# Normalising an attention pair: eight VectorE products of 32 partitions in place of DMA copies and one product

## The diff under test

The DMAs, `r` and their semaphore are gone. VectorE multiplies 32 partitions x 256 columns at a time, with `rcp` read from the 32 partitions where it was made. The product stands one step behind the pair's `oo` (three before); the `oo` of even pairs comes two steps later; there are nine `p` buffers (eight before). ScalarE takes the reciprocals ahead of that step's exponentials, not behind them.

```diff
-NPB = 8
+NPB = 9
...
-PV_STEP = (6, 7)
+PV_STEP = (8, 7)
 PV_STEP_LAST = 6
-NORM_AFTER = 3
+NORM_AFTER = 1
...
-        rbuf = sb("r", [128, 512], F32)
...
             def sums(t, p):
                 n = 8 * t + p
                 lane.wait_ge("DE", n + 1)
-                lane.wait_ge("RB", 128 * n)
+                lane.wait_ge("NM", n)
...
+                if b in pv_at:
+                    sums(*pv_at[b])
                 if 0 <= t < NT and not paired:
                     exps(b, t, TILES[i])
                 elif paired and b % 2 == 0:
                     exps2(b, t, slot, TILES[i])
-                if b in pv_at:
-                    sums(*pv_at[b])
...
             def normalise(t, p):
                 n = 8 * t + p
-                lane.wait_ge("RB", 128 * n + 128)
+                lane.wait_ge("RC", n + 1)
                 lane.wait_ge("PV", n + 1)
                 if p == 0 and t >= 2:
                     lane.wait_ge("DN", done("P", t - 2, 3, 1))
-                dve.tensor_tensor(out=ofm[t % 2][:, 512 * p:512 * (p + 1)], in0=oo[:, :], in1=rbuf[:, :], op=ALU.mult
-                                  ).then_inc(sems["NM"], 1)
+                for r0 in range(0, 128, 32):
+                    for q0 in (0, 256):
+                        s0 = 64 * (r0 // 64) + 32 * (q0 // 256)
+                        m = dve.tensor_tensor(out=ofm[t % 2][r0:r0 + 32, 512 * p + q0:512 * p + q0 + 256],
+                                              in0=oo[r0:r0 + 32, q0:q0 + 256], in1=rcp[s0:s0 + 32, :], op=ALU.mult)
+                m.then_inc(sems["NM"], 1)
...
-            def spread(t, p):
-                n = 8 * t + p
-                lane.wait_ge("RC", n + 1)
-                lane.wait_ge("NM", n)
-                for g in range(4):
-                    hp, q0 = g // 2, 256 * (g % 2)
-                    for d in range(2):
-                        r0 = 64 * hp + 32 * d
-                        sp.dma_start(out=rbuf[r0:r0 + 32, q0:q0 + 256], in_=rcp[32 * g:32 * g + 32, :]
-                                     ).then_inc(sems["RB"], 16)
...
-                if number(t, slot, i) - 1 in pv_at:
-                    spread(*pv_at[number(t, slot, i) - 1])
```

More of the change, by code:

```diff
@@ L276, in build_nc @@
         dn = [ps(f"dn{i}", 512) for i in range(2)]
-        sem_names = ["SC", "DN", "DE", "PV", "EX", "MK", "EA", "EV", "LN", "RC", "RB", "NM", "Z", "XA", "BS", "MV", "AM", "SL", "QL",
+        sem_names = ["SC", "DN", "DE", "PV", "EX", "MK", "EA", "EV", "LN", "RC", "NM", "Z", "XA", "BS", "MV", "AM", "SL", "QL",
                      "PL", "GH", "GO", "GN", "GD", "GV", "GR", "GM", "GX", "QA", "QB", "QC", "XB", "AD",
```

## What the kernel has to compute

```
xn = layernorm(x)
q, k, v = split(xn @ w_in.T)                       # 16 heads of 64
p = softmax(where(0 <= delta <= 512, q k^T/8 + slope_h * delta, -inf))
attn = (p @ v) @ w_out.T
xq, s = round(xn / (amax(|xn|)/127)), amax(|xn|)/127 # per row
ffn = (xq @ weight_q.T) * s * weight_scale + bias
out = x + attn + ffn
```

## Where the time went without the edit

| | |
|---|---|
| time, median of 3 runs | 1680.68 us (1680.21 to 1683.2) |
| the profiled execution: its time, and the span of its slowest core | 1672.0 us, 1670.4 us |
| TensorE matmul busy | 1545.0 us (92%) |
| VectorE busy | 858.4 us (51%) |
| ScalarE busy | 936.4 us (56%) |
| TensorE busy in 0 to 100, 100 to 200, 200 to 300 us | 61.48, 79.48, 94.20 us |
| TensorE busy in 300 to 500 us (a stretch of 200 us) | 191.96 us |
| DMA share in the same four stretches | 0.83, 0.70, 0.55, 0.56 |
| VectorE's product L807: count, mean | 128, 690 ns |
| TensorE's dense groups waiting for `ofm` of L807, whole span | 3.9 us, once |
| copies `r<-rcp` on the SP queue | 1024, of 32.0 KB, 1.9 us from issue to landing |

### Its profile

The page is one execution under the profiler, slowest core; times in us unless marked ns, Lnnn a source line. Parts: engine busy times, 40 slices in busy tenths (PEclk is TensorE's granted clock), DMA queues, the critical chain, the costliest instruction groups (busy, mean ns, idle before and its releaser), DMA issues.

```text
span 1670.4 us, 39491 instructions; the slowest of 8 cores (1659.9 to 1670.4 us)
## 1 busy us (share of the span) xinstructions
PE 1545.0 (92%) x12844; PEld 718.5 (43%) x12844; DVE 858.4 (51%) x1592; ACT 936.4 (56%) x1998; POOL 820.4 (49%) x1234
## 2 busy tenths in 40 slices
PE   6658899999999999999999999999999899999998
PEld 3223344444443444444443444444444344444443
DVE  4423645646464454745646364564636446474363
ACT  5324666666643656666653566666664366666661
POOL 5314544546455454544556454544635545454263
PEclk9878999999999999999999999999999999999999
DMA  9866664654655455474555646465465645447443
GB/s 188 160 163 141 159 172 141 154 149 127 177 154 150 145 154 148 122 189 121 153 155 160 166 123 169 134 154 160 129 166 152 148 143 157 148 121 176 127 110 83
DMA packets 258048, 248.24 MB, mean 149 GB/s; under 512 B 156204, under 2 KB 189484, under 8 KB 257336
## 3 DMA queue, kind: packets, MB, share of 16 engines
q1 hardware_dynamic: 252664, 231.03, 50.1%
q0 software_dynamic: 5184, 14.68, 5.2%
HBM read 153.32 MB, written 37.75 MB: 114 GB/s over the span
## 4 chain that ended last, share of the span: by engine, by line
PE 52%; SPq 19%; DMA 7%; issue 7%; POOL 6%; DVE 5%; ACT 3%; DVEq 0%; POOLq 0%; ACTq 0%
PE dn L586 38%; SPq L1153 12%; DMA r<-rcp 6%; PE oo L628 4%; SPq L1116 3%; PE sc L536 3%; PE sc L551 3%; PE de L619 3%; ACT p L670 2%; SPq L1105 1%; DVE p L825 1%; POOL xqt L978 1%; SPq L1129 1%; POOL u L920 1%; SPq L1143 1%
## 5 line engine op out<-in xcount | busy, mean ns | idle before, releaser
L670 ACT ACTIVATE p<-sc,kbias_sb 128x256 bf16<-128x256 f32 (+3 forms) x1392 | 604.1, 520 | 409.5 <-PE sc L551 409.3
L586 PE MATMUL dn<-xnfm,wqk 128*128 128x512 bf16 x1920 | 449.6, 382 | 0.0
L920 POOL TENSOR_TENSOR u<-u,xres 128x256 f32<-128x256 f32 x240 | 170.1, 729 | 328.2 <-DVE u L799 328.1
L825 DVE TENSOR_TENSOR p<-p,tri_sb 128x512 bf16<-128x512 bf16 (+1 forms) x608 | 259.6, 432 | 101.3 <-ACT p L682 96.0
L586 PEld LDWEIGHTS dn<-xnfm,wqk 128*128 128x128 bf16 x1920 | 180.0, 98 | 227.8 <-issue 29.6
L586 PE MATMUL dn<-wq_sb,xqfm 128*128 128x512 bf16 x960 | 228.0, 380 | 31.6 <-DVE q L756 31.5
L586 PE MATMUL dn<-wout_sb,ofm 128*128 128x512 bf16 x1024 | 243.6, 382 | 3.9 <-DVE ofm L807 3.9
L586 PE MATMUL dn<-wv_sb,xnfm 128*128 128x512 bf16 x1024 | 243.9, 381 | 0.0
L628 PE MATMUL oo<-p,vst 128*32 128x512 bf16 (+3 forms) x3584 | 154.2, 305 | 30.7 <-DVE ofm L807 30.7
L807 DVE TENSOR_TENSOR ofm<-oo,r 128x512 bf16<-128x512 f32 x128 | 88.3, 690 | 183.3 <-DMA r<-rcp 183.1
L682 ACT ACTIVATE p<-sc 128x1024 bf16<-128x1024 f32 (+3 forms) x152 | 145.5, 960 | 54.5 <-PE sc L536 54.3
(11 more groups left out here) (81 smaller groups left out, 1409.9 us busy)
## 6 DMA issues: line engine op xcount, KB each, us to landing
wqk<-w2bf SPq DMA_DIRECT2D x224, 256.0 KB, 3.2
xres<-x SPq DMA_DIRECT2D x64, 512.0 KB, 4.6
r<-rcp SPq DMA_DIRECT2D x1024, 32.0 KB, 1.9
xpre<-x SPq DMA_DIRECT2D x62, 512.0 KB, 4.7
out<-u SPq DMA_DIRECT2D x124, 256.0 KB, 2.4
wqk<-w POOLq DMA_DIRECT2D x16, 256.0 KB, 8.7
w2bf<-wqk SPq DMA_DIRECT2D x16, 256.0 KB, 2.9
wq_sb<-w POOLq DMA_DIRECT2D x8, 256.0 KB, 11.3
```

The costliest lines, as they stand in the source:

```text
L586: m = pe.matmul(out=dn[g % 2][:, :], lhsT=lhs, rhs=rhs, start=(k == 0), stop=(k == 7))
L670: m = act.activation(out=pbuf[b % NPB][:, 512 * hp + c0:512 * hp + c1], in_=sc[b % 2][:, 512 * hp + c0:512 * hp + c1], func=AF.Exp, bias=k ...
L825: dve.tensor_tensor(out=pt, in0=pt, in1=m, op=ALU.mult).then_inc(sems["MK"], 1)
L920: pool.tensor_tensor(out=u[:, 256 * q:256 * q + 256], in0=u[:, 256 * q:256 * q + 256], in1=buf[:, 512 * half + 256 * q:512 * half + 256 * ...
```

## Expected

The prediction took TensorE to bound the kernel, busy 92% of the span. It summed 31 + 4 + 16 us gained against 23 + 9 + 8 us lost to 11 us faster, 1670 us, between 1645 and 1695.

## On the chip

The kernel now needs 6.4% more time.

| | before | after |
|---|---|---|
| time, median | 1680.45 us | 1787.51 us |
| ratio, 95% interval | | 1.0638 (1.0614 to 1.0662) |
| span of the profiled execution | 1670.4 us | 1786.6 us |
| TensorE busy, 0 to 200 us | 140.96 us | 161.65 us |
| TensorE busy, 300 to 500 us | 191.96 us | 176.84 us |

The change made the kernel 6.4% slower. In the first 200 us TensorE works more than before, and less everywhere behind that: in a steady stretch of 200 us it works 177 us where it worked 192.

The account below looks back on a forecast made before the run.

Parts of the forecast that it names:

- 51 us in three terms: Predicted gains: 31 us from early TensorE waits, 4 us at the end, 16 us of waits for masks.
- 46 us of waits in the first 300 us: TensorE's early waits, 25.9 us for the product and 20.0 us for masks behind it; two thirds, 31 us, counted as gained.
- The 16 us at the masks: Steady stretch: TensorE's 15.8 us of waits for masks should vanish, since the sums stand further behind them.
- the 4 us at the end: End of the kernel: TensorE's 3.9 us wait for ofm goes, 4 us gained.
- The estimate of the eight products at half of 0.69 us each, 2.8 us: VectorE, steady stretch: eight half-column products take 2.8 us, so VectorE is held about 0.9 us longer per pair.
- the 25 waits for a late copy of q: Steady stretch: TensorE's waits for q's copy, behind the product, each grow by 0.9 us, 23 us lost.
- 9 us on the copy of k: Odd pairs: the product now stands in front of the copy of k, an estimated 9 us lost.
- added work against removed waiting on VectorE: Steady stretch: an exchange of the product's wait, about 1.1 us, for longer products; VectorE held about 0.9 us longer per pair.
- 8 us lost by reciprocals in front of the exponentials: ScalarE: reciprocals go first, so scores find the exponentials late, 8 us lost.
- strongest way to the other side: Half the early 46 us returns; four pairs in each of 13 blocks pay 0.9 us: 48 lost, 23 gained, 1706 us.

## Review

### Why the prediction was wrong

The prediction was 1670 us, faster by 11; the kernel took 1787.51 us, slower by 107. The main cause is that eight products of 32 partitions hold VectorE for 3.45 us a pair, in front of the copies that free TensorE's two `dn` banks. With these eight put back into one product of 0.69 us (without picking the right partitions of the reciprocals), and all else as changed, the kernel took 1556.27 us. So the eight cost 231 us, and the rest of the change gained some 124 us.

**The gain, forecast as 51 us in three terms, was more than twice that.** The mechanism fits: the product's wait for the DMAs held masks, copies and the next `oo`. Taking only the DMAs away, with one product in the old place, brought 1558.82 us, 122 us less than before, and TensorE's waits for these three nearly vanished. Of 46 us of waits in the first 300 us the prediction counted two thirds; in that kernel nearly all went. It also let the 31.5 us of waits for the copy of q stand as if they were not the DMAs' doing; they fell to 0.7 us. The 16 us at the masks came as forecast, but not only for the reason given, that the sums stand further behind them: they went in the old places too once the DMAs were gone (2.5 us left), and in the old places with eight products the masks cost 77.7 us from 300 to 1500 us. Of the 4 us at the end little came: 2.8 of 3.9 us are left.

**The estimate of the eight products at half of 0.69 us each, 2.8 us, was too low: they took 3.45 us.** A product of half the columns takes 419 ns, not 345, since part of an instruction's time does not shrink with its columns; and the eight do not overlap at all (8 x 0.419 = 3.35 us, 3.45 with the gaps). The Trainium skill's page "VectorE: DVE Perf Modes", section "The TRN2 errata — SBUF-src ops pay a fixed extra latency per instruction", has `(N+151)/0.96` ns for an fp32 `tensor_tensor` add, checked there at 512 and 2048 columns. An estimate from it for 256 columns is 424 ns; the trace's 419 ns agrees. The same page of the Trainium skill, section "Two Vector instructions with no wait between them", has a model by which an instruction waits until all earlier ones are finished when an input or its output starts in another group of 32 partitions than the last one in the same memory. Here each product reads `rcp` from another such group than the one in front of it, and the trace agrees: no overlap. With four products of 64 partitions, every second one stays in its group: these start 0.33 and 0.35 us after the one in front, the third, on the other half, 0.42 us, and the four took 1.52 us, less than their 4 x 0.416 us.

**That the 25 waits for a late copy of q would each grow by 0.9 us, 23 us in all, is the step that failed.** It charged TensorE only where it already waited, and beside that put 9 us on the copy of k. The waits for q did grow by 0.9 us in the mean (31.5 us in 29, 92.2 in 47). But a longer hold also makes waits where there were none: waits for VectorE's copies rose from 29 for q and 1 for u (32.1 us) to 47 for q, 31 for k and 26 for u (176.8 us). With the eight products put back into one, 3.5 us of such waits were left.

While a copy out of one bank is outstanding, TensorE can fill the other, a group of 1.9 us; this is the lead behind which a hold can hide. At one place of the changed kernel's trace VectorE had about 2.5 us, by an estimate from the rows, between the start of the products and the moment when the copy of q had to begin. The products, a mask and a reduction took 4.9 us, and TensorE stood still for 2.44 us. With four products of 64 partitions it stood still for 0.59 us at a place of the same order. Over the whole kernel a hold of 1.52 us a pair cost 28 us beside one of 0.69 us, 0.2 us a pair; the next 1.93 us cost 203 us, 1.6 us a pair over 128 pairs. The same eight products with four of them moved behind the next copy gave a ratio of 1.0088 to the kernel before, in place of 1.0638, with no less work. They still cost some 135 us beside one product; at a place of that kernel where the copies of k and q follow one another, what each was late by added up to a wait of 2.04 us.

**It also set added work against removed waiting on VectorE, 2.1 against 1.1 us a pair.** The waiting was 122.2 us over roughly 100 executions, which is 1.2 us; the 0.9 us that the prediction went on with is 2.1 less 1.2. That the two are alike to whatever stands behind them on VectorE fits what was measured. Taking the DMAs away, with the 183.1 us that the product waited for them over the whole span, gained 122 us:

```profile
DVE ofm L807 <- DMA r<-rcp: 183.1, 109, 14.0
```

Adding 353 us of work (128 x 2.76) cost 231 us: two thirds of either. The prediction did not price its own net so: it counted 51 us gained, and 23 and 9 us lost for a hold that it took to be longer on the whole. Two thirds is no law, as the 28 us for 106 us of work (128 x 0.83) show; but both should have gone by one measure.

**TensorE's clock took a part that the prediction did not have.** After some of the new waits its granted clock falls to the lower level. TensorE's timeline of the changed kernel:

```profile
921.10 1.67 PE L585 MATMUL dn<-wout_sb,ofm 128*128 128x512 bf16 x7 [0.16 <-issue]
925.22 3.35 PE L585 MATMUL dn<-wq_sb,xqfm 128*128 128x512 bf16 x8 [2.44 <-DVE q L755]
```

and the same stretch by windows (stretch, length, busy us of PE, PEld, DVE, ACT, POOL, granted clock, DMA share, GB/s):

```profile
920.00:925.00 5.00, 2.62 (x14) 0.82 (x12) 4.86 (x11) 2.21 (x4) 0.00 (x0) 1.00 0.85 229
925.00:930.00 5.00, 4.78 (x41) 1.89 (x42) 3.22 (x8) 0.35 (x1) 3.47 (x6) 0.66 0.28 104
```

TensorE was busy 2.62 of 5 us, and the group behind that took 3.35 us where it otherwise takes 1.89; the clock of 0.66 is a stretch partly at 1.2 GHz and partly at 2.4. Such groups (`wq_sb`) took 403 ns a matmul in the mean, 379 ns with one product. With eight products in the old places TensorE was busy 1622.4 us, with one product there 1524.4 us, for the same 12844 matmuls: 98 of 345 us of span are slower matmuls, the rest is standing still. The kernel before paid for its waits in this way too: it was busy 1545.0 us for the same 12844, so some 20 of the 122 us that taking the DMAs away gained are faster matmuls (mean granted clock 0.982 before, 0.998 without the DMAs). For the changed kernel itself that division is not exact, since 191 of its matmul records are missing.

**The terms for ScalarE and for the places.** The prediction had 8 us lost by reciprocals in front of the exponentials: with these put back the kernel took 1786.14 us, so there is no such cost. It had 9 us lost by the product's new place for odd pairs, in front of the copy of k: with the eight products TensorE waited 50.6 us for that copy, with one in the same place not at all. So it is the hold that counts there. The places do nothing for a short hold (1556.27 us in the new, 1558.82 us in the old) and help a long one (1787.51 against 1901.14 us). The range, 1645 to 1695 us, failed with the same step as the sum: even its strongest way to the other side, 1706 us, named the right place, the next copy out of `dn`, but had four pairs a block, half of them, paying 0.9 us each. Measured, the eight products cost 1.8 us for every pair (231 us over 128).

What stays open: the kernels with one product and with four take the reciprocals where they lie, so the 1556 us are the price of the hold and no version of this change; how to get the reciprocals in place without DMAs and without the long hold was not tried. No hold between 1.52 and 3.45 us in one piece was run, so the length at which the price sets in is not shown. With the eight products in two pieces 135 us stayed; how much of that is VectorE's total work, and how much the places of the two pieces, was not separated.

### What to carry to other kernels

Price an instruction on an in-order engine by its hold, work and wait alike, against the lead that the limiting engine has at that place (here a second bank, a group of 1.9 us). In this kernel a hold within the lead was nearly free, and of what went past it most was paid (1.6 of every 1.93 us), at many places and not only where a wait was seen already. Splitting an instruction by partitions multiplied its time: eight parts, four groups of partitions by two halves of the columns, took five times the 0.69 us of the whole. Where the work must stay, let the waiting copies in between the parts; that gave back some 96 of 231 us here.

### What the runs showed of the hardware

Eight `tensor_tensor` of 32 x 256 on changing partitions took 3.45 us, with no overlap (419 ns each), while four of 64 x 256, two on each half, took 1.52 us at 416 ns each. The products on changing partitions started 0.43 us apart, those that stayed on their half 0.33 to 0.35 us. After a wait of TensorE for VectorE's copy, recorded as 2.44 us, the granted clock fell (0.66 in the 5 us from 925) and the next group took 3.35 us in place of 1.89; after another that was recorded as just as long it did not fall (1.00 in the 5 us from 900). The mean clock of the slowest core was 0.975 with the eight products and 0.997 with one.
